# Two-layer conditioned attention and experts on one core: scores issued between turning and values, first batch conditioned by channel halves, second tile's rows loaded ahead of weights

### What does this kernel compute?

```python
x = x + L0_attn(cond(x, f, f, w, u, t))     # 16 heads, cross-head mixing of logits and of probabilities
x = x + L0_ffn(cond2(x, f, f, w2, u2, t))   # 16 experts, top 4, and a shared expert
x = x + L1_attn(cond(x, ...))               # 32 query heads, 8 key heads, rotary
x = x + L1_ffn(cond2(x, ...))               # 8 experts, top 2, three layers 256-512-512-256

def cond(r, k, v, w, u, time_emb):
    tf = sigmoid(sum(time_emb))
    decay = exp(-exp(w)) * (0.5 + 0.5 * tf)
    ek = exp(minimum(k, 30)); ekv = ek * v
    nf, df = forward scans of ekv, ek;  nb, db = backward scans
    euk = exp(minimum(u + k, 30))
    num = nf + nb - ekv + euk * v
    den = df + db - ek + euk
    return sigmoid(r) * (num / maximum(den, 1e-8)) * (0.8 + 0.2 * tf)

# inside L0_attn, for the 16 heads n:
logits = q @ k.T, then a rank-2 mixing of the logits over heads on each side, causal mask
probs = softmax(logits), then a rank-2 mixing of the probabilities over heads
o = probs @ v;  return o @ w_o.T
```

### Which lines change?

In the first attention, `scores(p)` is split: the products, the mask and the wait for `s_read` stay in `scores`, and the second-rank terms become `second_terms`. The scores of pair p+1 are issued after pair p-1 is turned and before its values. At the entry, the bounds and exponentials of batches 1 to 3 come after the conditioning of batch 0. That conditioning runs channel half by channel half, and the first projections take half 0 for all four outputs and then half 1. In the last mixture of experts, the rows of tile 1 are loaded before the second part of tile 0's weights.

```diff
@@ SyncE, last mixture of experts
             tile_rows(0)
+            tile_rows(1)
             tile_weights(0, 1)
-            tile_rows(1)
             tile_weights(1)
@@ ScalarE
             exp_slice(0)
-            act.wait_ge(c_dve, 7)
-            act.activation(ek[:, :, T:], ek[:, :, T:], ACT.Exp).then_inc(c_act, 1)
...
             sigmoid_batch(0)
+            act.wait_ge(c_dve, 8)
+            act.activation(ek[:, :, T:], ek[:, :, T:], ACT.Exp).then_inc(c_act, 1)
@@ VectorE, first slice
-                def rest_bounded():
-                    dve.wait_ge(ld["x"], 48)
-                    cs(dve.tensor_scalar(ek[:, :, T:], kT[:, :, T:], 30.0, None, ALU.min))
+                def finish_first(c):
+                    if c == 0:
+                        dve.wait_ge(sums_out, nth + 1)
+                    dve.wait_ge(*done["invert"])
+                    st(dve.scalar_tensor_tensor(fac[:, 0, c, cols], num[:, c], oscale[:, 0:1], den[:, c],
+                                                ALU.mult, ALU.mult))
+                    st.settle()
+                    if c == 0:
+                        dve.wait_ge(sig_ready, 1)
+                    ins = dve.scalar_tensor_tensor(xc[:, c], sig[:, c], 1.0, fac[:, 0, c, cols], ALU.add, ALU.mult)
+                    if c == 0:
+                        cs(ins)
+                    else:
+                        st.tell(ins, xc_ready, 1)
 
                 if first:
-                    return [lambda: forward(num, ekv), rest_bounded, lambda: backward(backn, ekv), own_term, lambda: forward(den, ek),
-                            lambda: backward(backd, ek), first_sums, floor, *(lambda q=q: invert(q) for q in range(4)), finish]
+                    return [lambda: forward(num, ekv), lambda: backward(backn, ekv), own_term, lambda: forward(den, ek),
+                            lambda: backward(backd, ek), first_sums, floor, lambda: invert(0), lambda: invert(1),
+                            lambda: finish_first(0), lambda: invert(2), lambda: invert(3), lambda: finish_first(1)]
...
-            condition_batch(0, 0, 1)
+            dve.wait_ge(ld["x"], 48)
+            cs(dve.tensor_scalar(ek[:, :, T:], kT[:, :, T:], 30.0, None, ALU.min))
@@ TensorE, projections of batch 0
+                if b == 0:
+                    for k in range(CT):
+                        if k == 0:
+                            pe.wait_ge(c_dve, 7)
+                        else:
+                            pe.wait_ge(xc_ready, 1)
+                        for c in range(4):
+                            ins = mm(ps[:, 6 + c // 2, (c % 2) * T:(c % 2 + 1) * T], dw1[:, k, c * P:(c + 1) * P],
+                                     xc[:, k], k + c % 2 == 0, k == CT - 1, True)
+                            if k and c % 2:
+                                ins.then_inc(projected, 1)
+                    return
@@ TensorE, pairs of heads
-                    for n in pair:
+
+                def second_terms(p):
+
+                    for n in (2 * p, 2 * p + 1):
                         pe.wait_ge(dg_pre, b * N0 + n + 1)
...
+                scores(0)
                 for p in range(N0 // 2 + 1):
                     if p < N0 // 2:
-                        scores(p)
+                        second_terms(p)
                     if p:
                         turn(2 * p - 2)
                         turn(2 * p - 1)
+                    if p + 1 < N0 // 2:
+                        scores(p + 1)
+                    if p:
                         values(p - 1)
```

More of the change, by code:

```diff
@@ L970, in finish @@
                     dve.wait_ge(*done["invert"])
-                    if first:
-                        dve.wait_ge(sums_out, nth + 1)
                     st(dve.scalar_tensor_tensor(
@@ L1663, in hidden0 @@
             def hidden0(b):
+                if b == 0:
[10 more added lines that the diff above has]
+                    return
                 pe.wait_ge(xc_ready, b + 1)
-                if b:
-                    pe.wait_ge(tail_act, (b - 1) * 6 + 2)
+                pe.wait_ge(tail_act, (b - 1) * 6 + 2)
                 for c in range(4):
```

### Where does the old version spend its time?

The page is one execution under the profiler, slowest core; times in us unless marked ns, Lnnn a source line. Parts: engine busy times, 40 slices in busy tenths (PEclk is TensorE's granted clock), DMA queues, the critical chain, the costliest instruction groups (busy, mean ns, idle before and its releaser), DMA issues.

```text
span 1153.0 us, 18483 instructions
## 1 busy us (share of the span) xinstructions
PE 977.0 (85%) x6328; PEld 699.4 (61%) x6328; DVE 807.0 (70%) x2080; ACT 581.1 (50%) x1444; POOL 211.7 (18%) x175
## 2 busy tenths in 40 slices
PE   1889888988898889889988989779898985998995
PEld 1667666766676667664555656523332464987884
DVE  6678878887788778884388887567667772454542
ACT  2388638863786378631233332146566733454442
POOL 1101020102010201027333333100000050322223
PEclk9999999999999999979999999979999987999998
DMA  9999700000000000024488885515464548676772
GB/s 264 247 231 232 162 1 1 1 1 2 1 2 1 1 1 2 1 103 167 141 267 271 284 270 165 187 73 217 149 219 167 199 152 292 209 241 195 235 217 28
DMA packets 75965, 161.30 MB, mean 140 GB/s; under 512 B 10706, under 2 KB 57310, under 8 KB 71776
## 3 DMA queue, kind: packets, MB, share of 16 engines
q1 hardware_dynamic: 66992, 145.52, 41.0%
q0 software_dynamic: 8880, 14.60, 4.9%
HBM read 127.68 MB, written 62.62 MB: 165 GB/s over the span
## 4 chain that ended last, share of the span: by engine, by line
PE 50%; DVE 16%; DMA 14%; ACT 9%; issue 6%; POOL 3%; SPq 1%; ACTq 0%; POOLq 0%; DVEq 0%
PE ps L1658 46%; DMA out<-arena 7%; DMA arena<-in_w0all 3%; DMA made<-arena 3%; DVE arena L1439 2%; POOL out L532 2%; ACT arena L633 1%; ACT arena L618 1%; DVE arena L1107 1%; POOL slots L521 1%; DVE arena L1069 1%; ACT arena L626 1%; PE ps L1758 1%; ACT arena L611 1%; DVE arena L1131 1%
## 5 line engine op out<-in xcount | busy, mean ns | idle before, releaser
L1658 PE MATMUL ps<-arena 128*128 128x256 f16 (+15 forms) x4712 | 769.4, 339 | 62.7 <-ACT arena L626 19.6
L1658 PEld LDWEIGHTS ps<-arena 128*128 128x128 f32 (+8 forms) x4712 | 527.6, 148 | 234.9 <-issue 98.4
L1642 DVE CAST arena<-arena 128x256 f16<-128x256 f32 x120 | 37.2, 310 | 95.9 <-ACT arena L845 95.9
L1439 DVE TENSOR_REDUCE arena<-ps 128x4 f16<-128x1024 f32 (+1 forms) x48 | 58.8, 1228 | 49.8 <-PE ps L1658 49.7
L845 ACT ACTIVATE arena<-ps,arena 128x256 f32<-128x256 f32 x120 | 55.6, 474 | 57.9 <-PE ps L1658 56.0
L1131 DVE SCALAR_TENSOR_TENSOR arena<-arena 128x128 f32<-128x128 f32 x240 | 84.0, 412 | 0.7 <-issue 0.3
L469 POOL TENSOR_TENSOR den<-den,backd 128x512 f32<-128x512 f32 x8 | 10.5, 1308 | 402.9 <-DVE euv L947 402.9
L633 ACT ACTIVATE arena<-ident,arena 128x128 f32<-128x128 f32 x256 | 81.0, 391 | 0.0
L532 POOL DMA_INDIRECT out<-arena x30 | 47.3, 1577 | 146.6 <-DMA out<-arena 76.7
L1098 DVE SCALAR_TENSOR_TENSOR arena<-arena,ps 128x128 f32<-128x128 f32 (+1 forms) x128 | 47.2, 410 | 37.7 <-PE ps L1658 31.5
L501 POOL DMA_INDIRECT made<-arena x47 | 53.0, 1128 | 103.1 <-DVE arena L1352 102.1
(11 more groups left out here) (281 smaller groups left out, 1258.4 us busy)
## 6 DMA issues: line engine op xcount, KB each, us to landing
arena<-split SPq DMA_DIRECT2D x14, 2048.0 KB, 9.2
arena<-in_w0all SPq DMA_DIRECT2D x47, 608.0 KB, 5.1
slots<-in_blank SPq DMA_DIRECT2D x17, 1040.0 KB, 16.0
arena<-in_w1all SPq DMA_DIRECT2D x16, 1024.0 KB, 6.6
split<-arena SPq DMA_DIRECT2D x32, 512.0 KB, 3.8
slots<-in_blank SPq DMA_DIRECT2D x9, 1072.0 KB, 18.8
arena<-slots SPq DMA_DIRECT2D x47, 130.0 KB, 3.6
side<-made SPq DMA_DIRECT2D x8, 512.0 KB, 5.4
```

The costliest lines, as they stand in the source:

```text
L1439: dve.tensor_reduce(out, ps[:, at:at + 2].rearrange("p j (r s) -> p j r s", r=nr), X, ALU.max, negate=True).then_inc(max1_done, 1)
L1658: return pe.matmul(o, l, r, start=start, stop=stop, skip_group_check=shared)
```

### How long did it take before?

| | |
|---|---|
| median of three runs | 1159.49 us |
| the profiled execution's own time | 1154.83 us |
| its span in the profile | 1153.0 us |
| mean granted TensorE clock | 0.956 |
| PE (TensorE) busy | 977.0 us, 85% |
| DVE (VectorE) busy | 807.0 us, 70% |
| ACT (ScalarE) busy | 581.1 us, 50% |
| POOL (GpSimd) busy | 211.7 us, 18% |

### Faster or slower?

New time over old: 0.9889, so faster.

The changed kernel takes 1146.08 us (median of 7 runs, 1141.47 to 1153.67), the one before 1159.49 us (median of 7 runs, 1155.71 to 1164.05). The ratio is 0.9889, with a 95% interval of 0.9861 to 0.9916. The profiled executions took 1141.47 us (span 1139.7 us), the fastest of the seven, and 1154.83 us (span 1153.0 us), which is also faster than all seven before.

A forecast was written before the change was run, and what follows sets the result against it. Each stage hands the residual to the next, so all three places were taken to lie on the path that sets the end: 5.2 + 9 + 5.3 = 19.5 us, from 1159.5 to 1140 us, range 1132 to 1148.

The forecast's parts named there:

- the last term: Last mixture of experts: loading the second tile's rows first removes TensorE's 6.40 us wait; 5.3 us kept after waits for weights.
- the second: Attention head pairs: next pair's scores fill TensorE's wait for ScalarE's copy before the values; 9 us of a possible 13.
- Entry: Before the first projections: bounds moved behind conditioning, and conditioning by halves, let the projections end about 5.2 us sooner.
- Steady pairs: Attention pairs: next scores fill the 0.63 us wait, limited by VectorE's second read; 0.4 us a pair at best.
- the forecast's own rival: Attention: values behind scores' VectorE wait delay ScalarE's copies, 0.8 us in each of 32 pairs; 1174.6 us; slower 0.02.
- The pairs' term: Attention pairs: 9 us of a possible 13, as ScalarE's normalisation limits the pair in 10 cases.

### Why the prediction held in total, and where it went wrong

The forecast was 1140 us (1132 to 1148) as a sum of three gains: 5.2 us at the entry, 9 us in the attention's head pairs, 5.3 us in the last mixture of experts, 19.5 us in all. The kernel went from 1159.49 to 1146.08 us, 13.4 us. The direction held and the time is in the range, but the last term failed and the second was right for a reason that was only partly the stated one.

**The cause of the measured gain is the entry and the order of the head pairs, with no gain shown for the rows.** Tried alone, the new entry gave a ratio of 0.9959 (0.9927 to 0.9990), the new order of pairs 0.9942 (0.9913 to 0.9970), and the rows ahead of the weights 0.9986 (0.9958 to 1.0014). Their product is 0.9887; the whole change measured 0.9889. As ratios of the same kernel these are about 4.8, 6.7 and 1.6 us of 13.4, each within 3 to 4 us either way. Within these intervals the three parts add up.

**Entry: the mechanism held, 5.2 us were forecast, about 4.8 us came.** Moving the other batches' bounds behind the first conditioning and splitting it by channel halves brought TensorE's start from 24.41 to 19.59 us. In the profiled execution only 3.86 us were left after the first projections, because these took 6.50 us and not 5.56. Over eight profiled executions, three with the old entry and five with the new, TensorE started 5.4 us earlier and the step after the projections 4.8 us. The projections' duration varied from 5.16 to 6.50 us, and took 0.6 us longer on average with the new entry. Longer matmuls make the difference: thirteen of the sixteen took 597 to 767 ns in the changed kernel, nine took 501 to 766 ns in the one before, and the rest some 380 ns. The forecast had TensorE at its low clock here. The longer matmuls start 427 ns apart and the shorter 216 ns, but the profile shows a granted clock of 1.00 throughout, so the traces don't settle it, and why the number of longer ones differs between executions stays open. The loads of input data, another thing that could have held up the earlier start, did not.

**Steady pairs: the mechanism right, its count too high.** The forecast said that the next scores would fill the wait of 0.63 us before the values, less what VectorE's second read of the scores still holds them up. The period went from 8.78 to 8.38 us and a wait of 0.23 us remained: 0.4 us a pair, as estimated. The forecast counted this as possible in all 32 pairs. But it holds for four periods in each batch, not for eight: 1.6 us a batch. In one period of each batch the new order costs 0.30 us (9.08 against 8.78 us), and one shorter step costs 0.10 us more. That is 1.2 us a batch, 4.8 us in four. The costly period is the one in which GpSimd adds up the scans' sums. Between VectorE's two reads of the scores stands a product over 128x512 elements, which takes 1.45 us there in place of 0.68 us, and the scores, which now wait for the second read, start after a wait of 0.86 us in place of 0.23. That product was slow there in the kernel before too (1.05 us), but the values came first and hid it. This is the forecast's own rival, that the scores' wait for VectorE holds up the values, in one pair out of eight. The Trainium skill says in "GPSIMD Engine Reference", Specifications, that GpSimd's SBUF interfaces are shared with VectorE, with contention for VectorE instructions in a 2-port perf mode or with two SBUF inputs. The trace agrees: that product and the maximum over 128x256 elements have two inputs in SBUF, and in the changed kernel's attention were slow in all four instances beside GpSimd's additions (1.45 and 1.48 us) and in none of the sixty others of each (at most 0.69 and 0.43 us); the reads of the scores, with one input in PSUM, took 0.47 us for their larger part in both cases. No run here takes the additions away.

**The pairs' term, 9 us, missed the granted clock.** The forecast took the wait for ScalarE's normalisation as a limit that would let less be won. It did not see that those waits also slow what follows. At the head of each batch TensorE waits 0.70 and 1.31 us for the first two normalisations. Behind them the granted clock falls to 0.50 (1.2 GHz in place of 2.4). So the first full pair took 10.09 us in the kernel before: 28 of its matmuls took 6.12 us where they take 4.49 us at the full clock. With the new order it takes 7.80 us when the clock does not fall and 9.3 to 11.0 us when it does. In the profiled execution of the change it did not fall in two batches of four, which brought the attention's gain to 9.4 us. That was luck of this execution, as the waits ahead were the same in all four batches. In two other profiled executions with the same order of pairs it fell in all four, and the gain was 5.8 us. So 9 us was near the better case; the lasting part is 5 to 6 us. With eight idle products in those waits the clock stayed at 1.00, the pair took 7.80 us in all four batches, the attention took 427.50 us in place of 431.50 to 435.10, and the kernel's ratio was 0.9811 (0.9773 to 0.9848). The Trainium skill describes such a case in "TensorE: Matmul & The Clock Gate", HAM oscillation: TensorE waits for its next input, is set back to half rate, and the next block of matmuls starts cold. The trace agrees on the fall, here behind two waits of at most 1.31 us each for ScalarE.

**Last mixture of experts: the step that failed.** The forecast said that TensorE's wait of 6.40 us for the second tile's rows would go once they were loaded ahead of the weights, and kept 5.3 us of it. It counted a wait for weights as what could return. The wait went (1.20 us left), but 3.50 us came back at the third tile's rows. These lie in the same queue behind the second tile's 2 MB of weights and 1 MB of output, and TensorE now comes for them earlier. In three of four executions with this order, not in the changed kernel's own, the granted clock fell to 0.50 behind that new wait, and the next 96 matmuls took 11.89 to 13.11 us instead of 10.64 us. What counts for the end is the first scatter-add of finished rows, which comes after the third tile's turning. It came 32.6, 34.1 and 34.4 us after the stage's first load in three executions with the old order, and 33.1, 32.2, 32.2 and 34.2 us in four with the new one. From the first scatter-add to the last it takes 156 to 161 us with either order: GpSimd adds one tile's rows only when those of the tile before have landed, which it waits for 84.5 us in all, and SyncE waits for scatter-adds 11 times, 100.5 us in all, before it may load further tiles. From first load to end the stage took 202.3 us on average with the old order and 203.3 us with the new one, and from the first load of rows 198.2 and 199.0 us: nothing was won. With the third tile's rows ahead as well, that wait disappeared, the first scatter-add came after 28.1 us, and the stage took 196.5 us, in the one execution profiled. So the early wait was real, but taking away one wait and leaving the next in the same queue moved TensorE and not the end. Of the 6.8 us less than 203.3, some 4.8 are the earlier scatter-add; the other 2 lie within what the time from first scatter-add to last varies by. The whole kernel's ratio with it, 0.9846 (0.9796 to 0.9896), is not clear of the changed kernel's. A gain of up to 0.4% from the second tile's rows alone is not excluded by the times; no trace shows the expected 5.3 us reaching the end.

### What carries over to other kernels?

When a transfer is moved ahead in a queue, look for the next transfer in it that the same engine needs, and for the event that paces the rest of the stage; only what makes that event earlier counts. A wait of TensorE costs more than its length when the granted clock falls after it, here by 1.5 to 3.2 us more in the first full pair of the new order, so read the clock of the stretch behind a group of waits before pricing it, and expect such a stretch to differ between executions. When independent work is moved into a gap, it brings its own waits along: work that hid another engine's slow spell before may no longer do so.

### What did the runs show of the hardware?

- After TensorE had waited 0.70 and 1.31 us, with 0.55 us of turning between, the granted clock fell to 0.50 in 26 of 28 batches of the seven profiled executions without idle products, and the first full pair took 9.33 to 11.40 us. In the other two the clock stayed at 1.00 and the pair took 7.80 us.
- Keeping TensorE busy with products that nobody needs made a kernel faster: with eight idle products a batch the first full pair took 7.80 us in all four batches, where the same order without them took 9.33 to 11.03 us in ten of twelve batches.
- The clock's fall differs between executions: the same order of pairs gave 7.80, 7.80, 9.44 and 11.03 us in one execution, and 9.36, 10.96, 11.02 and 9.33 us in another.
- While GpSimd added tiles in SBUF, VectorE's maximum over 128x256 elements took 1.48 us instead of 0.42 us and its product over 128x512 elements 1.45 us instead of 0.68 us, both with two inputs in SBUF. Its reads of the scores, with one input in PSUM, kept their 0.47 us.
- Of TensorE's first sixteen matmuls the early ones started 427 ns apart and the last ones 216 ns apart, at a granted clock that the profile gives as 1.00 throughout.
